# A second attention's probabilities turned by DMA in 16-bit halves instead of by TensorE

## The chip, the cores and the metric

The kernel runs on one core of a Trainium2 chip. The core has engines that run their own instruction streams and meet through semaphores: TensorE (PE, with its weight loads shown apart as PEld), VectorE (DVE), ScalarE (ACT), GpSimd (POOL) and SyncE (SP, which here only issues DMA). SBUF and PSUM have 128 partitions; PSUM has eight banks of 128x512 f32. The metric is device time in microseconds (us).

## The reference, cut to what matters

Two layers, each with gated cross-attention and a gated feed-forward part, over four batches of 256 rows of 256 numbers (1024 rows), with a context of 512 rows for each batch. The change is in the second layer's attention:

```python
q = (hidden_states @ Wq + bq).reshape(b, s, NH, HD).transpose(0, 2, 1, 3)      # 16 heads of 128
k = (encoder_hidden_states @ Wk + bk).reshape(b, se, NKV, HD).transpose(0, 2, 1, 3)   # 4 groups
v = (encoder_hidden_states @ Wv + bv).reshape(b, se, NKV, HD).transpose(0, 2, 1, 3)
q = _rmsnorm(q, qn_w)
k = _rmsnorm(k, kn_w)
scores = jnp.einsum('bhsd,bhed->bhse', q, k) * scale + attention_mask[:, None, :, :]
probs = jax.nn.softmax(scores.astype(jnp.float32), axis=-1)
out = jnp.einsum('bhse,bhed->bhsd', probs, v)
return out.transpose(0, 2, 1, 3).reshape(b, s, NH * HD) @ Wo
```

All of it is in f32. The last feed-forward part rounds its activations and its three weights (gate, up, down) to block floating point with blocks of 32.

## The kernel before, in words

The stages follow one another: keys and queries of the first attention, the first attention itself (with the first feed-forward part woven in), keys and values of the second, the second attention, the last feed-forward part. The order on each engine is written out by hand; semaphores carry the dependences.

The second attention runs over four batches of 16 heads, that is 64 heads n, and each head has two tiles j = 2n and 2n+1 of 128 query rows by 512 keys: 128 tiles. For a head, `queries` (L679) projects the query on PE into bank 0; `query_copies` (L987, L988) on ACT writes the query and its square to SBUF; `query_squares` (L690) sums the squares on PE; `mean_squares` (L1328) on DVE and `query_norm` (L354) on POOL turn the sum into the reciprocal root (a power of -0.5). For a tile, `scores1` (L702) multiplies with the keys into bank 1 or 2; `softmax_max` on DVE scales, adds the mask (L1341) and takes the maximum (L1344); `exps1` on ACT (L996) takes the exponential and its sum; `probabilities` on DVE takes the reciprocal of the sum (L1350) and multiplies (L1351). Then the tile must be turned, since the keys have to lie along the partitions for the next product: `p_columns` (L712) makes four f32 transposes of 128x128 on PE into bank 3 or 4, and `p_copy` (L1006) on ACT copies them to SBUF, into one of two buffers sP, each for one head. `values1` (L723) multiplies with the values into bank 5, `o_copy` (L1015) brings the result to SBUF, and `project1` (L744) adds the head's share of the output product into bank 6, over all 16 heads of a batch.

DVE's loop over tiles u does, in this order: one step of side work, `probabilities(u + 2)`, in odd u `mean_squares(u // 2 + 3)`, and `softmax_max(u + 3)`. The side work is, in tiles 0 to 7 of a batch, the normalization and rounding of the batch before (`input_step`), and in tiles 8 to 28 the rounding of the last part's weights (`weight_step`, 21 steps a batch, seven to a chunk of 512 columns; L1367 to L1389). At the end of a batch DVE adds the output (L1485) to x. The rounded weights are transposed on PE in four of the heads (`weight_columns`, with `weight_copy` at L1022 on ACT).

There are two buffers for scaled scores and two for exponentials: `exps1(j)` waits until tile j-2 has been transposed. SP issues the loads and, in the first attention, one DMA transpose per head of 128x2048 16-bit numbers (L240); in the second attention it has nothing to do, and POOL only the powers.

Of the kernel before, what the change touches and what calls it, by code (L numbers as in the profile page):

```python
# [5 lines left out]
def build_flamingo(nc, x_d, ctxT_d, mask_d, rows_d, cols_d, Wq0_d, Wkv0_d, Wp0_d, w1T_d, w3T_d, w2T_d,  # L6
# [31 lines left out]
    with ctx:  # L38
# [39 lines left out]
        mx_raw = view(raw_at, [NM, MC])  # L78
        mx_q = view(raw_at, [NM, 2 * MC], bf16)
# [15 lines left out]
        rows = view(take(NROW), [NROW])  # L95
# [16 lines left out]

        r1 = take(16640)
# [39 lines left out]
        sP = [view(r2, [SE // P, 2 * P]), view(w0 + 2048, [SE // P, 2 * P])]  # L153
        qT1 = view(w0 + 4096, [4, 2 * P])
        qsq = view(w0 + 3072 + 2048, [2, 2 * P])
        oT1 = view(r2 + 1024, [2, 2 * P])

# [11 lines left out]
        def bank(k, dt=f32):  # L169
# [5 lines left out]
        ld_x, ld_w0, ld_wq0, ld_rows, ld_mx, ld_tern, ld_w1, ld_late = (  # L175
            sem(n) for n in ("ld_x", "ld_w0", "ld_wq0", "ld_rows", "ld_mx", "ld_tern", "ld_w1", "ld_late"))
# [33 lines left out]
        for kb, S, k in [(0, 20, 0), (1, 24, 1)] + [(4 * b + 2 + i, 34 + 32 * b + s0, k) for b in range(NB - 1)  # L210
# [6 lines left out]

        q_mm, q_T, q_ss, q_ms, q_r = (sem(n) for n in ("q_mm", "q_T", "q_ss", "q_ms", "q_r"))
        l_qk, l_s, l_nb, l_ex, l_p, l_tp, l_pt, l_pv, l_o, l_wo, y_used = (
            sem(n) for n in ("l_qk", "l_s", "l_nb", "l_ex", "l_p", "l_tp", "l_pt", "l_pv", "l_o", "l_wo", "y_used"))  # L220
# [7 lines left out]
        @block.sync  # L228
        def _(sp):
            sp.dma_start(Wkv0, Wkv0_d.rearrange("(c p) n -> p c n", p=P)).then_inc(ld_w0, 16)  # L230
            for n in range(4):
                sp.dma_start(ctxT[:, :, n * 512:(n + 1) * 512],
                             ctxT_d[:, n * 512:(n + 1) * 512].rearrange("(c p) t -> p c t", p=P)).then_inc(ld_ctx[n], 16)
            sp.dma_start(Wq0, Wq0_d.rearrange("(c p) n -> p c n", p=P)).then_inc(ld_wq0, 16)

            def dma_transposes(u, h):

                sp.wait_ge(exp_done, u + 1)
                sp.wait_ge(pv_done, u + 1)
                sp.dma_start_transpose(PT_dma[h % 4], e16[:, h % 4, :]).then_inc(dt_done[h % 4], 16)  # L240

            for u in range(NU):
                dma_transposes(u, u)

            sp.wait_ge(pv_done, 4 + NU)
            sp.wait_ge(exp_done, NU)
            sp.dma_start(Wq1, Wq1_d.rearrange("(c p) n -> p c n", p=P)).then_inc(ld_late, 16)
            sp.dma_start(Wo1, Wo1_d.rearrange("(h p) n -> p h n", p=P)).then_inc(ld_late, 16)
            out_v = out_d.rearrange("(t p) d -> p t d", p=P)

            sp.wait_ge(ct_y, NB)
            flat = mx_raw.rearrange("p i c -> p (i c)")
            for i, (w, k) in enumerate(((Wg_d, 8), (Wu_d, 8), (Wd_d, 2))):
                sp.dma_start(flat[:, i * 2048:(i + 1) * 2048].rearrange("p (k d) -> p k d", k=k),
                             w.rearrange("(k p) d -> p k d", p=P)).then_inc(ld_mx, 16)
            for t in range(NT):
                sp.wait_ge(f_out, t + 1)
                sp.dma_start(out_v[:, t:t + 1, :], x[:, t:t + 1, :]).then_inc(s_out, 16)
            sp.wait_ge(s_out, 16 * NT)
# [3 lines left out]
        def _(po):  # L263
# [96 lines left out]

            for n in range(3):
                query_norm(n)
            for n in range(NB * H1):
                if n % H1 == 1 and n > H1:
                    input_norm(n // H1 - 1)
                if n + 3 < NB * H1:
                    query_norm(n + 3)
# [14 lines left out]
        def _(pe):  # L382
# [322 lines left out]
            def p_columns(j):  # L705
                if j >= NU1:
                    return
                pe.wait_ge(l_p, j + 1)
                if j >= 2:
                    pe.wait_ge(l_pt, j - 1)  # L710
                for k in range(SE // P):
                    last = nc.tensor.transpose(bank(3 + j % 2)[:, k * P:(k + 1) * P], sE[:, j % 2, k * P:(k + 1) * P], idf)  # L712
                last.then_inc(l_tp, 1)

            def values1(n):

                pe.wait_ge(l_pt, 2 * n + 2)
                if n:

                    pe.wait_ge(l_o, n)  # L720
                b, g = n // H1, n % H1 // 4
                for k in range(SE // P):
                    last = nc.tensor.matmul(bank(5)[:, 0:2 * P], v1[:, b * (SE // P) + k, g * HD1:(g + 1) * HD1], sP[n % 2][:, k, :],  # L723
                                            start=(k == 0), stop=(k == SE // P - 1))
                last.then_inc(l_pv, 1)

            def weight_columns(i, bk):
                pe.wait_ge(mx_done, NM // 3 * (i // 2 + 1))
                if 1 <= i < 4:
                    pe.wait_ge(f_wTs, i)  # L730
                for k in range(8):

                    f = (i // 2) * 2048 + (k * D + (i % 2) * P if i < 4 else (i % 2) * INT + k * P)
                    last = nc.tensor.transpose(bank(bk, bf16)[:, k * P:(k + 1) * P], mx_q[:, f // MC, f % MC:f % MC + P], idb)
                last.then_inc(f_wT, 1)

            def project1(n):
                b, h = n // H1, n % H1
                pe.wait_ge(l_o, n + 1)
                if h == 0 and b:  # L740

                    pe.wait_ge(y_used, 2 * b)
                for a in range(2):
                    nc.tensor.matmul(bank(6)[:, a * D:(a + 1) * D], oT1[:, n % 2, a * P:(a + 1) * P], Wo1[:, h, :],  # L744
                                     start=(h == 0 and a == 0), stop=(h == H1 - 1), skip_group_check=True).then_inc(l_wo, 1)
# [8 lines left out]
            p_columns(0)  # L754
            query_squares(2)
            scores1(2)
            p_columns(1)
            for n in range(NH):
                scores1(2 * n + 3)
                queries(n + 3)  # L760
                values1(n)
                p_columns(2 * n + 2)
                scores1(2 * n + 4)
                query_squares(n + 3)
                p_columns(2 * n + 3)
                if n in weights_at:
                    weight_columns(weights_at[n], 7)
                project1(n)
# [3 lines left out]
            pe.wait_ge(l_pt, NU1)  # L772
# [49 lines left out]
        def _(act):  # L822
# [167 lines left out]
            def exps1(j):  # L990
                if j >= NU1:
                    return
                act.wait_ge(l_nb, j + 1)
                if j >= 2:
                    act.wait_ge(l_tp, j - 1)
                nc.scalar.activation(sE[:, j % 2, :], sS[:, j % 2, :], ACT.Exp, bias=st[:, 260 + j % 4:261 + j % 4],  # L996
                                     accum_out=st[:, 264 + j % 4:265 + j % 4]).then_inc(l_ex, 1)

            def p_copy(j):
# [3 lines left out]
                act.wait_ge(l_tp, j + 1)  # L1003
                if n >= 2:
                    act.wait_ge(l_pv, n - 1)
                nc.scalar.activation(sP[n % 2][:, :, a * P:(a + 1) * P], bank(3 + j % 2).rearrange("p (k n) -> p k n", k=SE // P),  # L1006
                                     ACT.Copy).then_inc(l_pt, 1)

            def o_copy(n):
# [5 lines left out]
                nc.scalar.activation(oT1[:, n % 2, :], bank(5)[:, 0:2 * P], ACT.Identity,  # L1015
# [13 lines left out]
            p_copy(0)  # L1029
            exps1(2)  # L1030
            p_copy(1)
            for n in range(NH):
                query_copies(n + 3)
                exps1(2 * n + 3)
                o_copy(n)
                p_copy(2 * n + 2)
                exps1(2 * n + 4)
                p_copy(2 * n + 3)
# [37 lines left out]
        def _(dve):  # L1076
# [380 lines left out]
            def weight_step(step, b):  # L1457
# [3 lines left out]
                at = bass.ds(n, 1)  # L1461
                mx_step(step, mx_raw[:, at, :].rearrange("p a c -> p (a c)"), mx_q[:, at, 0:MC].rearrange("p a c -> p (a c)"),
                        1, 6.0, mx_done, None)


            NI, NW = 8, 7 * NM // NB
            assert NI + NW <= NJ

            for b in range(NB):
                for j in range(NJ):  # L1470
                    if j < NI:
                        if b:
                            input_step(j, b - 1)
                    elif j < NI + NW:
                        if b == 0 and j == NI:
                            dve.wait_ge(ld_mx, 48)
                        weight_step(j - NI, b)
                    u = NJ * b + j
                    probabilities(u + 2)
                    if j % 2 == 1:  # L1480
                        mean_squares(u // 2 + 3)
                    softmax_max(u + 3)
                for a in range(2):
                    dve.wait_ge(l_wo, NJ * (b + 1))
                    V.scalar_tensor_tensor(out=x[:, 2 * b + a, :], in0=bank(6)[:, a * D:(a + 1) * D], scalar=st[:, 6:7], in1=x[:, 2 * b + a, :],  # L1485
                                           op0=ALU.mult, op1=ALU.add).then_inc(y_used, 1)
                dve.wait_ge(y_used, 2 * b + 2)
                dve.wait_ge(mx_done, (NM // NB) * (b + 1))
                if b:
                    dve.wait_ge(f_qa, b)  # L1490

# [77 lines left out]
```

## Time and profile before

| | us |
|---|---|
| median of 3 runs | 1084.28 (1084.24 to 1085.32) |
| the profiled execution | 1085.33 |
| its span, first to last instruction | 1083.3 |
| PE busy | 912.4 (84%) |
| DVE busy | 854.1 (79%) |
| ACT busy | 644.2 (59%) |
| POOL busy | 171.6 (16%) |
| mean granted TensorE clock | 0.909 of 2.4 GHz |

Busy times are sums over the whole span, and the stages have different limits; what bounds one stage is read from that stage alone. A group is named by its line (L702 is line 702 of the kernel before), engine and operation.

### The profile page before, as it was taken

To read this page: it belongs to the slowest core of one execution; us is meant where nothing else is said; L and a number is where in the kernel's file an instruction comes from. 1 tells how busy PE (TensorE), PEld (TensorE's weight loads), DVE (VectorE), ACT (ScalarE), POOL (GpSimd) and SP (SyncE) were. 2 spreads that over 40 slices of the span, in tenths; PEclk is the share of its full clock that TensorE was granted. 3 is DMA by queue.
4 is the path that set the end of the run, shared out by engine and by line. 5 is a ranking of instruction groups with operands and counts; after the bars stand their busy time and mean duration, and the time that the engine had idled before them with its cause. 6 is when DMAs were issued, how large, how long until landed. Compare 5 with 4: busy or idle time off the path is not lost.

```text
span 1083.3 us, 16579 instructions
## 1 busy us (share of the span) xinstructions
PE 912.4 (84%) x5789; PEld 603.4 (56%) x5842; DVE 854.1 (79%) x1701; ACT 644.2 (59%) x1064; POOL 171.6 (16%) x291
## 2 busy tenths in 40 slices
PE   4687767778887887877896999999999999999765
PEld 3554223345454544444554777777777777777433
DVE  5545999999999998995653688788878887888696
ACT  0776666777867885883342555555555555665433
POOL 6530111101100110111231011111111111111022
PEclk9998556688988997898998999999999999999988
DMA  4400999999999997999003000000000000000000
GB/s 155 170 1 1 158 172 163 174 177 172 183 173 161 184 182 150 175 182 241 6 1 116 1 1 1 2 0 2 1 1 1 1 1 1 1 2 1 0 13 27
DMA packets 277682, 85.37 MB, mean 79 GB/s; under 512 B 266848, under 2 KB 274272, under 8 KB 277344
## 3 DMA queue, kind: packets, MB, share of 16 engines
q1 hardware_dynamic: 273712, 78.40, 38.6%
q10 hardware_dynamic: 3888, 5.91, 1.6%
q8 instruction: 47, 0.77, 0.3%
q14 instruction: 35, 0.29, 0.1%
HBM read 16.14 MB, written 1.05 MB: 16 GB/s over the span
## 4 chain that ended last, share of the span: by engine, by line
PE 50%; DVE 32%; issue 9%; ACT 5%; POOL 2%; DMA 1%; ACTq 0%; DVEq 0%; POOLq 0%; SPq 0%
DVE arena L1189 24%; PE PS L723 11%; PE PS L702 10%; PE PS L712 5%; PE PS L679 5%; PE PS L744 5%; PE PS L644 3%; ACT arena L843 2%; PE PS L690 2%; PE PS L499 2%; PE PS L543 1%; DMA arena<-in_x 1%; PE PS L571 1%; POOL arena L376 1%; PE PS L637 1%
## 5 line engine op out<-in xcount | busy, mean ns | idle before, releaser
L1189 DVE TENSOR_SCALAR_CACHE_REDUCE arena<-PS,arena 128x1024 f32<-128x1024 f32 x256 | 330.4, 1312 | 24.1 <-PE PS L499 7.8
L916 ACT ACTIVATE arena<-arena 128x2048 int16<-128x2048 f32 x128 | 256.3, 2002 | 100.6 <-POOL arena L317 100.0
L499 PE MATMUL PS<-arena 128*128 128x512 bf16 x463 | 177.9, 465 | 87.5 <-DVE arena L1189 82.9
L996 ACT ACTIVATE arena<-arena 128x512 f32<-128x512 f32 x128 | 92.6, 724 | 171.3 <-DVE arena L1344 171.1
L702 PE MATMUL PS<-arena 128*128 128x512 f32 x256 | 132.0, 597 | 0.0
L723 PE MATMUL PS<-arena 128*128 128x256 f32 x512 | 127.2, 390 | 1.5 <-ACT arena L1006 1.5
L499 PEld LDWEIGHTS PS<-arena 128*128 128x128 bf16 x512 | 34.5, 103 | 159.5 <-DVE arena L1189 149.6
L723 PEld LDWEIGHTS PS<-arena 128*128 128x128 f32 x512 | 92.5, 189 | 31.4 <-ACT arena L1006 20.3
L354 POOL TENSOR_TENSOR arena<-arena 128x2 f32<-128x2 f32 x64 | 44.5, 696 | 379.9 <-DVE arena L1328 379.9
L512 PEld LDWEIGHTS PS<-arena 128*128 128x128 f16 x2048 | 74.2, 100 | 46.3 <-issue 21.5
L1341 DVE SCALAR_TENSOR_TENSOR arena<-PS,arena 128x512 f32<-128x512 f32 x128 | 95.8, 749 | 1.8 <-POOL arena L354 0.8
L1344 DVE TENSOR_REDUCE arena<-arena 128x1 f32<-128x512 f32 x128 | 87.8, 686 | 4.4
L317 POOL TENSOR_TENSOR arena<-arena 128x1 f32<-128x1 f32 x128 | 31.0, 242 | 376.8 <-DVE arena L1189 376.8
L712 PE MATMUL PS<-arena 128*128 128x128 f32 x512 | 79.2, 277 | 5.4 <-DVE arena L1351 5.3
L1006 ACT ACTIVATE arena<-PS 128x512 f32<-128x512 f32 x128 | 74.4, 582 | 1.6 <-PE PS L712 1.6
L512 PE MATMUL PS<-arena 128*128 128x16 bf16 x2048 | 72.4, 171 | 3.3 <-DMA arena<-arena 3.3
L712 PEld LDWEIGHTS PS<-arena 128*128 128x128 f32 x512 | 63.6, 151 | 14.5 <-DVE arena L1351 7.9
L679 PEld LDWEIGHTS PS<-arena 128*128 128x128 f32 x256 | 49.1, 193 | 35.1 <-issue 30.8
L679 PE MATMUL PS<-arena 128*128 128x256 f32 x256 | 67.6, 387 | 1.1 <-ACT arena L921 0.9
L744 PE MATMUL PS<-arena 128*128 128x256 f32 x256 | 66.2, 381 | 0.6 <-ACT arena L1015 0.6
L1351 DVE TENSOR_SCALAR arena<-arena 128x512 f32<-128x512 f32 x128 | 62.5, 488 | 4.7 <-DVE arena L1350 0.2
L690 PEld LDWEIGHTS PS<-arena 128*128 128x128 f32 x256 | 39.2, 194 | 32.0 <-issue 29.6
(176 smaller groups left out, 1308.9 us busy)
## 6 DMA issues: line engine op xcount, KB each, us to landing
arena<-in_ctxT SPq DMA_DIRECT2D x4, 512.0 KB, 10.7
arena<-arena SPq DMA_TRANSPOSE x128, 4.5
arena<-in_Wq SPq DMA_DIRECT2D x1, 2048.0 KB, 7.6
arena<-in_Wo SPq DMA_DIRECT2D x1, 2048.0 KB, 13.7
arena<-in_x ACTq DMA_DIRECT2D x1, 1024.0 KB, 9.7
arena<-in_Wg SPq DMA_DIRECT2D x1, 1024.0 KB, 5.6
arena<-in_Wu SPq DMA_DIRECT2D x1, 1024.0 KB, 8.2
arena<-in_Wd SPq DMA_DIRECT2D x1, 1024.0 KB, 10.1
```

The costliest lines, as they stand in the source:

```text
L499: last = nc.tensor.matmul(bank(2 * half + n), QT[:, u, :], kT[:, (u % H0) // 2, half * 1024 + n * 512:half * 1024 + (n + 1) * 512], start= ...
L512: last = nc.tensor.matmul(bank(6 + half)[:, at:at + HD0], PT[u % 4][:, kb, :], v0[:, kb, at:at + HD0], start=(kb == 0), stop=(kb == NK - 1))
L679: last = nc.tensor.matmul(bank(0)[:, 0:2 * P], Wq1[:, c, h * HD1:(h + 1) * HD1], xqT[:, b, c, :], start=(c == 0), stop=(c == NC - 1))
L702: nc.tensor.matmul(bank(1 + a), qT1[:, n % 4, a * P:(a + 1) * P], k1T[:, g, b * SE:(b + 1) * SE], start=True, stop=True).then_inc(l_qk, 1)
L712: last = nc.tensor.transpose(bank(3 + j % 2)[:, k * P:(k + 1) * P], sE[:, j % 2, k * P:(k + 1) * P], idf)
L723: last = nc.tensor.matmul(bank(5)[:, 0:2 * P], v1[:, b * (SE // P) + k, g * HD1:(g + 1) * HD1], sP[n % 2][:, k, :], start=(k == 0), stop=( ...
L744: nc.tensor.matmul(bank(6)[:, a * D:(a + 1) * D], oT1[:, n % 2, a * P:(a + 1) * P], Wo1[:, h, :], start=(h == 0 and a == 0), stop=(h == H1 ...
L916: nc.scalar.activation(e16[:, u % 4, :], nS[:, u % 2, :], ACT.Exp, bias=nb1[:, u % 2:u % 2 + 1], scale=-1.0, accum_out=sA[:, u:u + 1]).the ...
L996: nc.scalar.activation(sE[:, j % 2, :], sS[:, j % 2, :], ACT.Exp, bias=st[:, 260 + j % 4:261 + j % 4], accum_out=st[:, 264 + j % 4:265 + j ...
L1189: V.tensor_scalar(nS[:, u % 2, half * 1024:(half + 1) * 1024], PS[:, 2 * half:2 * half + 2, :].rearrange("p a b -> p (a b)"), nsq[:, u:u + ...
L1341: V.scalar_tensor_tensor(out=sS[:, j % 2, :], in0=bank(1 + j % 2), scalar=st[:, k:k + 1], in1=mask[:, a, :], op0=ALU.mult, op1=ALU.add).th ...
L1344: V.tensor_reduce(st[:, 260 + j % 4:261 + j % 4], sS[:, j % 2, :], AX.X, ALU.max, negate=True).then_inc(l_nb, 1)
```

## The change

In the second attention the tile is turned by DMA. A DMA transpose takes 16-bit elements, so the f32 tile is first taken apart into its two 16-bit halves: POOL copies them into two planes (`split`), SP issues one DMA transpose of 128x1024 16-bit numbers, and ACT puts the halves together in sP (`join`). There are three buffers on each side of the transpose. The four transposes on PE, the copy out of PSUM and their semaphore are gone. `values1` alternates between banks 4 and 5, `project1` between banks 6 and 3 by batch.

The order on the engines is moved. PE computes scores six and seven tiles ahead of the values instead of three and four, and queries four heads ahead instead of three. The mean of squares of a head is taken in even u instead of the odd u before it, so one tile later. `o_copy` stands ahead of the first join of a head. The output of a batch is added in tile 7 of the next batch, with `input_step` behind it, and the weight steps take the tiles around these. The weights' buffers are packed closer, and the third weight matrix (down) is loaded ahead of the transpose of tile 64, when the first half of the other two has been rounded.

```diff
@@ SP
-            for i, (w, k) in enumerate(((Wg_d, 8), (Wu_d, 8), (Wd_d, 2))):
-                sp.dma_start(flat[:, i * 2048:(i + 1) * 2048].rearrange("p (k d) -> p k d", k=k),
+            for i, w in enumerate((Wg_d, Wu_d)):
+                sp.dma_start(mx_flat[:, i * 2048:(i + 1) * 2048].rearrange("p (k d) -> p k d", k=8),
                              w.rearrange("(k p) d -> p k d", p=P)).then_inc(ld_mx, 16)
+            for j in range(NB * NJ):
+                if j == 2 * NJ:
+                    sp.wait_ge(mx_done, 6)
+                    sp.dma_start(mx_flat[:, 1024:3072].rearrange("p (k d) -> p k d", k=2),
+                                 Wd_d.rearrange("(k p) d -> p k d", p=P)).then_inc(ld_wd, 16)
+                sp.wait_ge(l_sp, j + 1)
+                if j >= NP:
+                    sp.wait_ge(l_pt, j - NP + 1)
+                sp.dma_start_transpose(TP_dma[j % NP], EP_dma[j % NP]).then_inc(pt_done[j % NP], 16)
@@ POOL
+            def split(j):
...
+                po.wait_ge(l_p, j + 1)
+                if j >= NP:
+                    po.wait_ge(pt_done[j % NP], 16 * (j // NP))
+                po.tensor_copy(EP[j % NP], sE[:, j % 2, :].bitcast(i16).rearrange("p (c i) -> p i c", i=2)).then_inc(l_sp, 1)
...
             for n in range(NB * H1):
-                if n % H1 == 1 and n > H1:
+                split(2 * n + 5)
+                if n % H1 == 2 and n > H1:
                     input_norm(n // H1 - 1)
-                if n + 3 < NB * H1:
-                    query_norm(n + 3)
+                split(2 * n + 6)
+                if n + 4 < NB * H1:
+                    query_norm(n + 4)
@@ PE
             for n in range(NH):
-                scores1(2 * n + 3)
-                queries(n + 3)
+                scores1(2 * n + 6)
+                queries(n + 4)
                 values1(n)
-                p_columns(2 * n + 2)
-                scores1(2 * n + 4)
-                query_squares(n + 3)
-                p_columns(2 * n + 3)
+                scores1(2 * n + 7)
+                query_squares(n + 4)
                 if n in weights_at:
                     weight_columns(weights_at[n], 7)
                 project1(n)
@@ ACT
-            def p_copy(j):
+            def join(j):
...
-                act.wait_ge(l_tp, j + 1)
+                act.wait_ge(pt_done[j % NP], 16 * (j // NP + 1))
                 if n >= 2:
                     act.wait_ge(l_pv, n - 1)
-                nc.scalar.activation(sP[n % 2][:, :, a * P:(a + 1) * P], bank(3 + j % 2).rearrange("p (k n) -> p k n", k=SE // P),
-                                     ACT.Copy).then_inc(l_pt, 1)
+                nc.scalar.activation(sP_halves[n % 2][:, :, a * P:(a + 1) * P, :].rearrange("p k q i -> p i k q"),
+                                     TP[j % NP].rearrange("p i (k q) -> p i k q", k=SE // P), ACT.Copy).then_inc(l_pt, 1)
...
             for n in range(NH):
-                query_copies(n + 3)
-                exps1(2 * n + 3)
+                query_copies(n + 4)
+                exps1(2 * n + 6)
                 o_copy(n)
-                p_copy(2 * n + 2)
-                exps1(2 * n + 4)
-                p_copy(2 * n + 3)
+                join(2 * n + 3)
+                exps1(2 * n + 7)
+                join(2 * n + 4)
                 if n in weights_at:
                     weight_copy(weights_at[n], 7)
@@ DVE
             for b in range(NB):
                 for j in range(NJ):
...
+                    elif j < Y_AT:
+                        weight_step(j, b)
+                    elif j < Y_AT + NI:
+                        if j == Y_AT:
+                            outputs_added(b - 1)
+                        input_step(j - Y_AT, b - 1)
...
                     probabilities(u + 2)
-                    if j % 2 == 1:
-                        mean_squares(u // 2 + 3)
+                    if u % 2 == 0 and u:
+                        mean_squares(u // 2 + 2)
                     softmax_max(u + 3)
```

## Rows read from the trace of the kernel before

**Rows 1.** One window: us; PE, PEld, DVE, ACT, POOL busy (instructions); clock; DMA.
```profile
597.90:1012.16 414.26, 412.06 (x2009) 307.30 (x2008) 331.63 (x750) 238.09 (x560) 44.45 (x64) 1.00 0.00 1
```

**Rows 2.** Chain of waits in one head: start, us, what.
```profile
640.31 0.44 PE PS L712 x4
...
641.95 0.49 PE PS L712 x4
```

**Rows 3.** Timeline of one head: start, us, engine, line, operation, [idle before, releaser].
```profile
641.98 0.16 DVE L1328 TENSOR_SCALAR arena<-PS 128x2 f32<-128x2 f32 x1 [0.40 <-PE PS L690]
642.09 0.75 DVE L1341 SCALAR_TENSOR_TENSOR arena<-PS,arena 128x512 f32<-128x512 f32 x1
...
642.88 0.69 DVE L1344 TENSOR_REDUCE arena<-arena 128x1 f32<-128x512 f32 x1
...
643.48 0.42 DVE L1387 TENSOR_SCALAR arena<-arena 128x512 f32<-128x512 f32 x1
...
643.60 0.72 ACT L996 ACTIVATE arena<-arena 128x512 f32<-128x512 f32 x1 [1.96 <-DVE arena L1344]
643.93 0.69 DVE L1389 TENSOR_TENSOR arena<-arena 128x512 bf16<-128x512 f32 x1
...
644.54 0.16 DVE L1350 RECIPROCAL arena<-arena 128x1 f32<-128x1 f32 x1
644.74 0.49 DVE L1351 TENSOR_SCALAR arena<-arena 128x512 f32<-128x512 f32 x1
...
645.14 0.74 DVE L1341 SCALAR_TENSOR_TENSOR arena<-PS,arena 128x512 f32<-128x512 f32 x1
```

**Rows 4.** Timeline of DVE behind a batch boundary.
```profile
705.47 0.75 DVE L1341 SCALAR_TENSOR_TENSOR arena<-PS,arena 128x512 f32<-128x512 f32 x1
...
711.56 0.75 DVE L1341 SCALAR_TENSOR_TENSOR arena<-PS,arena 128x512 f32<-128x512 f32 x1
```

**Rows 5.** Groups of POOL's instructions: count, busy us, mean ns, idle before.
```profile
L354 POOL TENSOR_TENSOR arena<-arena 128x2 f32<-128x2 f32 x64 | 44.5, 696 | 379.9 <-DVE arena L1328 379.9
...
L376 POOL TENSOR_TENSOR arena<-arena 128x1024 bf16<-128x1024 bf16 x8 | 15.1, 1892 | 37.9 <-DVE arena L1418 37.9
...
L271 POOL MEMSET arena<- 128x1024 f32 x1 | 1.0, 951 | 0.0
...
L275 POOL TENSOR_SCALAR_AFFINE_SELECT arena<-arena 128x128 f32<-128x128 f32 x1 | 0.3, 282 | 0.0
...
L264 POOL MEMSET arena<- 128x128 f32 x1 | 0.2, 204 | 0.3 <-POOLq L1559 0.3
```

**Rows 6.** Timeline of POOL and DVE at two places of other stages.
```profile
28.97 0.69 DVE L1122 TENSOR_TENSOR arena<-arena 128x512 f32<-128x512 int16 x1 [0.85 <-POOL arena L303]
29.01 1.60 POOL L301 TENSOR_TENSOR arena<-arena 128x512 f32<-128x512 f32 x1
...
1031.22 1.89 POOL L376 TENSOR_TENSOR arena<-arena 128x1024 bf16<-128x1024 bf16 x1 [7.67 <-DVE arena L1418]
1031.26 1.88 DVE L1414 TENSOR_SCALAR arena<-arena 128x16 f32<-128x16 f32 x1
```

**Rows 7.** Two lines of the kernel: durations in ns, min/median/max.
```profile
L301 POOL TENSOR_TENSOR arena<-arena x8: 1090/1600/1622, 25.3 to 59.3; 128x512 f32<-128x512 f32 x8
...
L1414 DVE TENSOR_SCALAR arena<-arena x12: 176/182/1884, 716.9 to 1072.0; 128x32 f32<-128x32 f32 x8, 128x16 f32<-128x16 f32 x4
```

**Rows 8.** The line of the first attention's 128 DMA transposes, 128x2048 each.
```profile
DMA to landing us min/median/max: 4.2/4.5/6.5
```

**Rows 9.** Groups of ACT's instructions: count, busy us, mean ns, idle before.
```profile
L916 ACT ACTIVATE arena<-arena 128x2048 int16<-128x2048 f32 x128 | 256.3, 2002 | 100.6 <-POOL arena L317 100.0
...
L987 ACT ACTIVATE arena<-PS,arena 128x256 f32<-128x256 f32 x64 | 30.3, 474 | 17.5 <-PE PS L679 17.5
...
L1022 ACT ACTIVATE arena<-PS 128x1024 bf16<-128x1024 bf16 x6 | 6.0, 1015 | 1.0 <-PE PS L734 1.0
```

**Rows 10.** Timeline of DVE behind the last head.
```profile
1020.33 0.88 DVE L1485 SCALAR_TENSOR_TENSOR arena<-PS,arena 128x256 f32<-128x256 f32 x2 [5.14 <-PE PS L744]
```

## What the change will do to the time

> **What bounds the kernel now.** I read the busy share of the second attention first, then the chain of waits inside one head, then the timeline of the same head engine by engine. From the fourth tile's scores to the last tile's the stage lasts 414.26 us, PE is busy for 412.06 of them and the granted clock is 1.00, the level of 2.4 GHz [rows 1]. That is 124 tiles, 62 heads, 6.68 us a head. Inside a head the chain lies on PE throughout; the two groups of transposes (L712) that the change takes away hold it for 0.44 and 0.49 us [rows 2]. So PE needs 6.68 - 0.93 = 5.75 us a head afterwards, and the question is what comes next.
>
> Next is a ring between DVE and ACT. DVE's program holds, per tile, a step of side work ("filler": weight or input rounding), then reciprocal and multiplication of tile j, then score scaling and maximum of tile j+1; the exponential of j+1 on ACT must end before the next reciprocal. In [rows 3]: scaling at 642.09, maximum 642.88, exponential 643.60, reciprocal 644.54, multiplication 644.74, next scaling 645.14: 3.05 us. The two filler operations (0.42 and 0.69) lie inside the 1.66 us between maximum and reciprocal. The other tile of the head was held up: the mean of squares (L1328) sat 0.40 us for PE [rows 3]. Where nothing held it, after a batch boundary, two tiles took from 705.47 to 711.56, that is 6.09 us with the mean of squares in it [rows 4]. Twice 3.05 with the mean's own 0.11 (641.98 to 642.09) gives 6.21. I take 6.14 a head between these. It is shorter than PE's present 6.68 and longer than PE's 5.75 to come, so the ring becomes the bound.
>
> **The change part by part.** Times are made against the profiled execution, 1085.33 us (span 1083.3); it stands 1.05 above the median of the runs, 1084.28.
>
> *Transposes off PE, means of squares a tile later, two banks for the values and for the output sums.* These free PE and remove the 0.40 us wait: the squares now reach DVE a tile earlier than it asks. 62 x (6.68 - 6.14) = **-33.5 us** (-29 to -37 by the two ends).
>
> *Split on POOL.* It is new: one copy of 128x1024 16-bit halves per tile, 128 of them, issued when the multiplication ends (0.49 us after its start, and I allow 0.05 for the signal). No row shows a POOL copy with one input. From below: a fill of the same count, no input, 0.951 us. From above: a two-input operation of the same count, 1.892. Between: at 128 elements a one-input operation (affine select) took 0.282 against the fill's 0.204, and 0.951 times that ratio is 1.31; halving the two-input time, as if each read set the pace, gives 0.95 [rows 5]. I take 1.1, between the last two. POOL's load is then 2 x 1.1 + 0.70 (the pow of L354, [rows 5]) = 2.9 of 6.14 us: not a bound in itself. The queue on POOL: the pow of a head now stands behind a split. Measured from the multiplication's start it ends at 0.54 + 1.1 + 0.05 + 0.70 = 2.39; the scaling that needs it comes at about 3.5. Free up to a split of 2.2 us.
>
> What it costs DVE is another matter. POOL and DVE hold each other up: beside a POOL operation of 1.89 us a DVE operation that has a median of 0.18 took 1.88, ending with it; and POOL's L301 took 1.60 where it started into a DVE operation with two SBUF inputs (L1122), 1.09 at its shortest [rows 6, 7]. The maximum has one input and the scaling takes one of its two from PSUM: I charge them nothing. Most fillers are of the kinds in these rows. The Trainium skill (SBUF — State Buffer, "Who interferes with whom") states the same as an exclusive lock of a shared port pair: fast-mode DVE operations and, against a POOL read, those with two SBUF inputs wait for the whole POOL instruction. By that rule, too, the fillers are exposed.
>
> Sum for a split of 1.1, from the multiplication's start, with the steps of [rows 3]: scaling at 0.40 + 0.11 = 0.51, filler 1.39 later at 1.90, reciprocal due 2.43 after the scaling at 2.94 (an operation may overlap the one ahead by 0.08). In the half of the tiles where the pow follows, POOL is free only at 2.39. A filler of one operation (0.68; L1389's 0.69 in [rows 3]) then ends 0.05 late, two of 0.42 (0.88 with their gap) 0.25, the pair of 0.42 and 0.69 (1.12) 0.49; over a rounding chunk's seven steps, six of them exposed (four of about 0.68, one of each pair), 0.93 us. Each of the 7 steps occurs 12 times, half of them here: 6 x 0.93 = 5.6, with the input steps **+6 us**. In the other half POOL is free at 1.64, before the filler wants it: nothing.
>
> *DMA transposes on SP, 128 of half the size.* In the first attention those of 128x2048 landed in 4.2 to 6.5 us [rows 8]. The join of tile j comes right behind the exponential of j+3, some 8 us after the split: hidden, even at 6.5. If it weren't, the join would wait at the head of ACT's queue with the next exponential behind it, and the ring with that. The SP queue holds a later load of the third weight matrix ahead of tile 64; what it delays fits in the same slack. Behind SP's waits stand only later transposes and, after the last, the output stores.
>
> *Join on ACT in place of the copy from PSUM.* 128x1024 halves: from below 1.01 (128x1024 from PSUM), from above 2.002 (a 2048-wide 16-bit result from SBUF) [rows 9]; by its count it is nearest the first, I take 1.05. ACT per head: two exponentials of 0.72 and their accumulator reads 1.6 ([rows 3]), two joins 2.1, two query copies of 0.47 that overlap 0.85, value copy the same as one of these ([rows 9]): 5.0 of 6.14. Behind the odd exponential stand join and query copies, 0.81 + 1.05 + 0.85 = 2.7 of 3.1: covered. In the four heads that also carry a weight copy (1.01, [rows 9]) it is 3.7: 4 x 0.65 = **+2.6**.
>
> *Output added seven tiles into the next batch.* Its two additions (0.88 together, [rows 10]) stand ahead of a filler that fills the cover: 3 x 0.9 = **+2.7**. Its wait for PE is long met there.
>
> *Fill and drain.* At the start the fourth tile's scores now stand behind a fourth query and its squares: **+1** (0 to 1). At the end, from the last scaling (1012.16) to the last addition (1020.33) is 8.2 us [rows 1, 10]. Now: 3.1 to the end of the multiplication, split 1.1, landing about 3 for half the size (up to 4.5), join 1.05, values 2.0, copy 0.5, output 1.1, signals 0.6: 12.5, so **+4.3** (up to 6).
>
> Sum: -33.5 + 6 + 2.6 + 2.7 + 1 + 4.3 = -16.9, hence 1068.4 for such an execution and about 1067 for the median.
>
> **Rivals.** *A slow split (the other side).* The place is POOL, the mechanism the mutual blocking above. At 1.31 us the same sum over the fillers gives 14 instead of 6: 1075. At 1.65, 29: 1090. At the two-input 1.89, about 50: 1111. It decides from about 1.55 us on. For it: no row shows a copy, and 16-bit strided input may be slow; against it: fill and half of two inputs agree on 0.95. The Trainium skill (GPSIMD Engine Reference, "Performance pitfalls for Q7 kernels") has about 1.9 cycles an element for short-strided reads, an estimate of 1.7 us here, and by it the kernel would be slower at some 1092; no row decides it.
>
> *A slow join.* At 2.0 us ACT needs 1.6 + 4.0 + 0.85 + 0.45 = 6.9 a head, over 6.68: 62 x 0.25 + 7 of the other terms that stay = +22, 1106. Against: no 1024-wide row is above 1.02.
>
> *The change doesn't do what it says.* The ring doesn't shorten, because the joins wait for DMA or the means of squares still wait for PE; the period stays near 6.68 and drain and fill are added: 1090. Against: landings would have to exceed 8 us, and the squares are ready in time: the query copies end 2.7 us after the odd exponential starts, PE's squares take about 1 us from there or from the scores ahead of them, and DVE asks at 3.07 + 1.5 = 4.6. I put that slack at 0.2 to 0.9 us; it is thin, which is what speaks for this rival.
>
> **How the numbers follow.** A difference under 0.2% (2 us) counts as none; the runs of this kernel spread by 0.1%. Forecast with a split up to 1.2: 0.55, own range 1060 to 1076. Split 1.2 to 1.5: 0.11, 1071 to 1082. About even: 0.05. Slow split: 0.16, 1086 to 1111. Slow join: 0.05. Ring not freed: 0.08. Faster 0.66, same 0.05, slower 0.29. The range from 1059 (no blocking at all, split 0.95) to 1094 takes in the first three, the unfreed ring and the nearer part of the slow split, about 0.8.
>
> **What would show it.** Right: about 6.1 to 6.3 us a head, DVE's scaling 3.05 to 3.1 apart, PE busy under 95%, L1328 without a wait, POOL copies of about 1.1. Blocking: longer means for fillers such as L1389 or L1387 than 0.69 and 0.42, in even tiles only. Wrong: POOL copies of 1.6 or more, joins well over 1.05, ACT or DVE waiting for DMA, or a granted clock that falls because PE now has gaps.

## The result, and the profile after

| us | before | after |
|---|---|---|
| median of 5 runs on one chip | 1085.32 (1084.24 to 1087.42) | 1059.35 (1054.07 to 1059.75) |
| the profiled execution | 1085.33 | 1054.07 |
| its span | 1083.3 | 1052.0 |

The ratio is 0.9748, 95% interval 0.9730 to 0.9767: 26.0 us faster by the medians, where the forecast had 17. On the forecast's 1084.28 it gives 1057.0, 10 us under the forecast and 2 us under the lower end of its range. The profiled execution of the changed kernel is some 5 us below its other runs. Its second attention began 4.4 us sooner (first score scaling at 584.30 us against 588.72 before), ahead of everything that the change touches. In another profile of the same kernel (experiment e1: 1059.6) that scaling came at 589.02, and the stage behind it ran alike. So 4.4 of the 31.3 us between the two profiled executions are not the change.

Lines are those of the changed kernel from here on: score scaling L1378 (L1341 before), maximum L1381, exponential L1028, reciprocal L1387, multiplication L1388, means of squares L1365, power L380, split L393, DMA transpose L281, join L1038, copy of the output sums L1047, output product L776.

The stage from the fourth tile's scaling to the last tile's, as in [rows 1] (us; PE, PEld, DVE, ACT, POOL busy and instructions; clock; DMA share; GB/s), changed kernel:

```profile
593.72:976.11 382.39, 358.03 (x1489) 264.80 (x1488) 322.98 (x749) 321.26 (x557) 171.44 (x187) 0.99 0.47 89
```

It lasts 382.39 us where it lasted 414.26, 6.17 us a head instead of 6.68. PE was busy for all but 2.2 us of it and now is for 94%; the granted clock stays at 0.99, the level of 2.4 GHz, in spite of the gaps. The engines' shares of the whole span, changed kernel:

```profile
PE 862.6 (82%) x5330; PEld 558.1 (53%) x5330; DVE 845.0 (80%) x1701; ACT 732.3 (70%) x1064; POOL 305.3 (29%) x419
```

In the chain of waits inside a head (start, us, what) PE held [rows 2]. Of the changed kernel's chain these are the longest pieces of one tile; not one is PE's:

```profile
697.29 0.17 DVE arena L1387
...
697.53 0.36 issue
697.89 0.15 DVE arena L1365
698.04 0.67 DVE arena L1378
...
698.74 0.70 DVE arena L1381
...
699.57 0.52 issue
700.09 0.20 ACT arena L1028
...
700.37 0.17 DVE arena L1387
```

That is the ring: scaling, maximum, exponential with its accumulator read, reciprocal, multiplication, next scaling. L1365 sits in it without waiting, where it waited 0.40 us before [rows 3]. Scalings stand 3.01 and 3.09 us apart by turns, 6.10 a head.

The new operations and the side steps, groups of the changed kernel from 605 to 970 us (count | busy, mean ns | idle before, releaser); POOL and ACT first, then DVE:

```profile
L393 POOL COPY arena<-arena 128x1024 int16<-128x1024 int16 x118 | 122.7, 1040 | 196.0 <-DVE arena L1388 196.0
L380 POOL TENSOR_TENSOR arena<-arena 128x2 f32<-128x2 f32 x59 | 42.3, 716 | 0.0
```

```profile
L1038 ACT ACTIVATE arena<-arena 128x1024 int16<-128x1024 int16 x119 | 160.6, 1349 | 0.0
```

```profile
L1421 DVE SCALAR_TENSOR_TENSOR arena<-arena 128x512 f32<-128x512 f32 x23 | 15.6, 680 | 0.0
...
L1365 DVE TENSOR_SCALAR arena<-PS 128x2 f32<-128x2 f32 x60 | 9.1, 152 | 0.7 <-PE PS L732 0.7
L1412 DVE TENSOR_TENSOR arena<-arena 128x512 f32<-128x512 f32 x12 | 8.2, 681 | 0.0
...
L1417 DVE TENSOR_SCALAR arena<-arena 128x512 int32<-128x512 int32 x12 | 5.0, 417 | 0.0
```

The split takes 1.04 us, the join 1.35 us and never waits for the DMA in this stretch. The side steps have the lengths that they had before: 0.68 and 0.42 us. One line of the DMA transposes tells how long they take:

```profile
DMA to landing us min/median/max: 3.0/3.0/4.8
```

Why the side steps are not held up is seen in an even tile, where the forecast had charged for it (timeline of the changed kernel, POOL and DVE):

```profile
704.33 1.04 POOL L393 COPY arena<-arena 128x1024 int16<-128x1024 int16 x1 [2.17 <-DVE arena L1388]
...
705.02 0.69 DVE L1381 TENSOR_REDUCE arena<-arena 128x1 f32<-128x512 f32 x1
705.33 0.70 POOL L380 TENSOR_TENSOR arena<-arena 128x2 f32<-128x2 f32 x1
...
705.63 0.68 DVE L1421 SCALAR_TENSOR_TENSOR arena<-arena 128x512 f32<-128x512 f32 x1
```

The copy ends at 705.37, ahead of the side step. The power is still under way when the side step starts, and the side step takes its usual 0.68. A copy in its place does hold DVE, as one spot of the fill shows, where a multiplication that usually takes 0.49 us took 0.90 and ended 0.29 us behind the copy:

```profile
591.13 1.04 POOL L393 COPY arena<-arena 128x1024 int16<-128x1024 int16 x1 [1.17 <-DVE arena L1388]
...
591.56 0.90 DVE L1388 TENSOR_SCALAR arena<-arena 128x512 f32<-128x512 f32 x1
```

### The profile page after: what moved, and what is told of

Same layout as the page of the kernel before. It is cut to its first block, busy times and chain, and to the rows that moved or that the text cites. A ratio compares the mean times of both kernels' runs of the same rounds, so it can differ in the third digit from the quotient of the medians.

```text
span 1052.0 us, 15985 instructions
## 1 busy us (share of the span) xinstructions
PE 862.6 (82%) x5330; PEld 558.1 (53%) x5330; DVE 845.0 (80%) x1701; ACT 732.3 (70%) x1064; POOL 305.3 (29%) x419
## 3 DMA queue, kind: packets, MB, share of 16 engines
HBM read 16.14 MB, written 1.05 MB: 16 GB/s over the span
## 4 chain that ended last, share of the span: by engine, by line
DVE 54%; issue 20%; PE 13%; ACT 8%; POOL 2%; DMA 2%; ACTq 1%; DVEq 0%; POOLq 0%; SPq 0%
DVE arena L1226 26%; DVE arena L1378 8%; DVE arena L1381 8%; PE PS L686 3%; ACT arena L1028 3%; ACT arena L875 2%; DVE arena L1387 2%; DMA arena<-in_x 1%; PE PS L585 1%; DVE arena L1365 1%; PE PS L541 1%; DVE arena L1426 1%; DMA arena<-arena 1%; POOL arena L418 1%; PE PS L446 1%
## 5 line engine op out<-in xcount | busy, mean ns | idle before, releaser
L541 PE MATMUL PS<-arena 128*128 128x512 bf16 x512 | 181.2, 441 | 84.1 <-DVE arena L1226 81.0
L393 POOL COPY arena<-arena 128x1024 int16<-128x1024 int16 x128 | 133.1, 1040 | 211.3 <-DVE arena L1388 211.2
L1038 ACT ACTIVATE arena<-arena 128x1024 int16<-128x1024 int16 x128 | 172.5, 1348 | 0.5 <-DMA arena<-arena 0.5
L1028 ACT ACTIVATE arena<-arena 128x512 f32<-128x512 f32 x128 | 92.4, 722 | 68.7 <-DVE arena L1381 68.7
L755 PE MATMUL PS<-arena 128*128 128x256 f32 x512 | 122.8, 383 | 0.9 <-ACT arena L1038 0.7
L755 PEld LDWEIGHTS PS<-arena 128*128 128x128 f32 x512 | 98.2, 192 | 16.2 <-ACT arena L1038 2.4
L1378 DVE SCALAR_TENSOR_TENSOR arena<-PS,arena 128x512 f32<-128x512 f32 x128 | 95.2, 743 | 2.1 <-PE PS L744 1.3
L776 PE MATMUL PS<-arena 128*128 128x256 f32 x256 | 72.3, 405 | 23.5 <-ACT arena L1047 23.5
L1381 DVE TENSOR_REDUCE arena<-arena 128x1 f32<-128x512 f32 x128 | 87.8, 686 | 4.4
L721 PE MATMUL PS<-arena 128*128 128x256 f32 x256 | 68.8, 393 | 1.8 <-DVE arena L1365 0.9
L721 PEld LDWEIGHTS PS<-arena 128*128 128x128 f32 x256 | 49.9, 196 | 36.4 <-issue 30.2
L1388 DVE TENSOR_SCALAR arena<-arena 128x512 f32<-128x512 f32 x128 | 62.7, 489 | 4.7 <-DVE arena L1387 0.2
L776 PEld LDWEIGHTS PS<-arena 128*128 128x128 f32 x256 | 43.3, 189 | 33.8 <-ACT arena L1047 30.4
L1387 DVE RECIPROCAL arena<-arena 128x1 f32<-128x1 f32 x128 | 20.8, 163 | 48.8 <-ACT arena L1028 48.3
L732 PEld LDWEIGHTS PS<-arena 128*128 128x128 f32 x256 | 38.9, 195 | 37.5 <-ACT arena L1020 21.6
```

Of the source, the lines that this page charges most:

```text
L393: po.tensor_copy(EP[j % NP], sE[:, j % 2, :].bitcast(i16).rearrange("p (c i) -> p i c", i=2)).then_inc(l_sp, 1)
L541: last = nc.tensor.matmul(bank(2 * half + n), QT[:, u, :], kT[:, (u % H0) // 2, half * 1024 + n * 512:half * 1024 + (n + 1) * 512], start= ...
L721: last = nc.tensor.matmul(bank(0)[:, 0:2 * P], Wq1[:, c, h * HD1:(h + 1) * HD1], xqT[:, b, c, :], start=(c == 0), stop=(c == NC - 1))
L755: last = nc.tensor.matmul(bank(4 + n % 2)[:, 0:2 * P], v1[:, b * (SE // P) + k, g * HD1:(g + 1) * HD1], sP[n % 2][:, k, :], start=(k == 0) ...
L1038: nc.scalar.activation(sP_halves[n % 2][:, :, a * P:(a + 1) * P, :].rearrange("p k q i -> p i k q"), TP[j % NP].rearrange("p i (k q) -> p ...
L1378: V.scalar_tensor_tensor(out=sS[:, j % 2, :], in0=bank(1 + j % 2), scalar=st[:, k:k + 1], in1=mask[:, a, :], op0=ALU.mult, op1=ALU.add).th ...
```

## The experiments

There are seven experiments, e1 to e4 on one chip beside 7 runs of the kernel before (median 1084.82), e5 to e7 on another beside 11 (1085.98). All ratios are to the kernel before; the changed kernel's own is 0.9748.

**e1, the changed kernel again**, to have its spread and a second profile.

> The changed kernel once more, unaltered, for a second profile. My reading of its first profile: scaling to scaling takes 3.01 and 3.09 us alternately, so 6.10 a head, against 6.68 before; the mutual blocking that I charged with 6 us does not occur. If so, the same spacings come back here whatever the total. The first profile was 5 us shorter than the other four runs; its second attention started 4.4 us earlier than in the kernel before, and I expect that part to vary, not the stage that was changed. Rival: the spacings differ from profile to profile, and then the gain of 26 us is partly chance.

Measured 1057.58 us, ratio 0.9755 (0.9715 to 0.9795). Fourth to last scaling 600.04 to 981.61, 381.6 us; gaps 3.01 and 3.09 again. The stage is the same in both profiles.

**e2, the copy on POOL made twice**: is the copy the thing that holds up DVE?

```diff
-                po.tensor_copy(EP[j % NP], ...).then_inc(l_sp, 1)
+                po.tensor_copy(EP[j % NP], ...).then_inc(l_s0, 1)
+                po.wait_ge(l_s0, j + 1)
+                po.tensor_copy(EP[j % NP], ...).then_inc(l_sp, 1)
```

> The POOL copy of each tile is done twice, the second after the first, so that POOL reads and writes from about 0.55 to 2.7 us behind the start of DVE's multiplication instead of 0.55 to 1.6. Theory A (a POOL copy holds up DVE operations in fast mode or with two SBUF inputs for its whole length, and costs nothing now only because it ends before the side work begins): side work starting at 1.8 to 1.9 waits until 2.7, delays of 0.4 to 0.9 us in six of seven weight steps, together +35 to +45 us on the changed kernel, about 1095 to 1105, and longer durations of those lines. Rival B (side work is not held up by a copy at all, as it was not by the pow): the queue on POOL still meets its due time, +0 to +3 us.

Measured 1099.76 us, ratio 1.0152 (1.0124 to 1.0181): 40.5 us more from the fourth to the last scaling than e1 (422.1 against 381.6), 3.40 a tile on average. The same side steps in e2's trace (its lines are two higher), from 605 to 1000 us, same columns:

```profile
L1423 DVE SCALAR_TENSOR_TENSOR arena<-arena 128x512 f32<-128x512 f32 x22 | 29.9, 1358 | 0.0
...
L1414 DVE TENSOR_TENSOR arena<-arena 128x512 f32<-128x512 f32 x11 | 15.6, 1422 | 0.0
L1419 DVE TENSOR_SCALAR arena<-arena 128x512 int32<-128x512 int32 x11 | 11.7, 1063 | 0.0
...
L1408 DVE TENSOR_SCALAR arena<-arena 128x16 int32<-128x16 int32 x11 | 9.0, 814 | 0.0
```

```profile
L380 POOL TENSOR_TENSOR arena<-arena 128x2 f32<-128x2 f32 x58 | 55.8, 962 | 0.0
```

0.68 became 1.36, 0.42 became 1.06, and 0.17 became 0.81. So a copy that reaches into the side steps holds these up. Not all kinds are held: the side step that is a maximum over blocks (L1406 here) starts inside a copy and takes 0.68 as before, and its tiles take 3.09 and 3.23. Tiles without a side step take 3.02 and 3.16. The maximum of the scores (0.686 in both) and the scaling from PSUM (0.743 and 0.745) are not lengthened. The rival "slow split" was a real mechanism at the wrong size of copy.

**e3, work put back on PE**: eight f32 transposes into an idle bank in each of the first 43 heads, as many as the change took away.

```diff
+            def idle_columns(n):
+                if n < 43:
+                    for k in range(SE // P):
+                        nc.tensor.transpose(bank(7)[:, k * P:(k + 1) * P], idf, idf)
...
                 values1(n)
+                idle_columns(n)
                 scores1(2 * n + 7)
                 query_squares(n + 4)
+                idle_columns(n)
```

> In heads 0 to 42 PE does eight f32 transposes of a constant into an idle bank, at the two places where it turned the tiles before; nothing waits for them. Theory A (the transposes' 0.93 us on PE were what held a head at 6.64 to 6.68): PE then needs about 5.5 + 0.93 = 6.45 a head, more than the ring's 6.10, and those 43 heads take 6.4 to 6.7 us while the later heads take 6.1: +13 to +24 us. Rival B (the gain came from the waits that went away, PE's load was never the point): the heads stay at 6.10 to 6.15, +0 to +2 us.

Measured 1072.88 us, ratio 0.9892 (0.9858 to 0.9925): some 15 us of the gain gone. Loaded heads take 3.02 + 3.42 = 6.44 us, the later ones 6.10. The chain inside a loaded head is PE alone again, with the idle transposes (L772) in it:

```profile
699.99 0.43 PE PS L755 x2
700.43 0.44 PE PS L772 x4
700.86 0.86 PE PS L744 x2
701.72 0.34 PE PS L732 x4
702.06 0.50 PE PS L772 x4
702.56 0.86 PE PS L781 x4
703.42 0.86 PE PS L744 x2
704.28 0.86 PE PS L721 x4
```

So PE's load was most of what the change relieved. The transposes' 0.94 us a head here cost only 0.34, since the ring hides the first 0.6; PE's own work without them is 6.44 - 0.94 = 5.50.

The loaded heads don't come back to the 6.64 us of a usual head before. The other 0.20 us is no transpose: in the kernel before, PE's weight loads for the values product waited for ACT's copy of the turned tile, as in this line of its timeline, and the eight products held the chain for 1.93 us (at 645.03), where e3's hold it for 1.73 (at 705.15).

```profile
704.75 1.60 PEld L723 LDWEIGHTS PS<-arena 128*128 128x128 f32 x8 [0.33 <-ACT arena L1006]
```

**e4, the ring loosened**: DVE takes reciprocal and multiplication one tile later, so that a whole further tile's work lies between an exponential and its reciprocal; POOL's order is moved to fit.

```diff
             softmax_max(2)
-            probabilities(1)
...
-                    probabilities(u + 2)
+                    probabilities(u + 1)
...
             split(3)
-            split(4)
             query_norm(3)
+            split(4)
             for n in range(NB * H1):
-                split(2 * n + 5)
                 if n % H1 == 2 and n > H1:
                     input_norm(n // H1 - 1)
-                split(2 * n + 6)
+                split(2 * n + 5)
                 if n + 4 < NB * H1:
                     query_norm(n + 4)
+                split(2 * n + 6)
```

> DVE multiplies tile u+1 instead of u+2 in its loop, so that a whole tile of other work lies between an exponential and the reciprocal that needs it; POOL's pow of a head moves ahead of the second split. Theory A (the ring of DVE and ACT, with the exponential's time inside it, bounds the changed kernel at 6.10 a head): the exponential drops out, and the next bound is PE's 5.5 to 5.75: -20 to -35 us, 1025 to 1040. Rival B (something else stands just behind, as ACT's order or the joins' wait for DMA, which loses a tile of lead): -5 us or less, or slower.

Measured 1035.55 us (1035.19 to 1037.86), ratio 0.9563 (0.9531 to 0.9595): 22 us under e1, and faster than both kernels. Its stage, columns as in [rows 1]:

```profile
599.13:956.39 357.26, 350.69 (x1489) 261.99 (x1489) 325.50 (x749) 318.55 (x557) 172.27 (x187) 0.99 0.50 94
```

5.76 us a head, with PE busy for 98% of it: PE is the main bound again. From 605 to 950 us some 63% of the chain lies on PE, and nearly all the rest on DVE, ACT and the time between their instructions. The power's move is not what gained the time, as in the changed kernel's trace the scaling waited for a power only once, 0.8 us in all. That the ring of DVE and ACT set the changed kernel's pace is shown by this run.

**e5, two more powers a head on POOL**, placed where side steps start inside them: does a power hold up DVE?

```diff
                 split(2 * n + 5)
...
+                if n:
+                    po.wait_ge(p_x, 2 * n)
+                po.tensor_tensor(st[:, 180:182], ones[:, 0:2], st[:, 128:130], op=ALU.pow).then_inc(p_x, 1)
                 split(2 * n + 6)
                 if n + 4 < NB * H1:
                     query_norm(n + 4)
+                po.wait_ge(p_x, 2 * n + 1)
+                po.tensor_tensor(st[:, 180:182], ones[:, 0:2], st[:, 128:130], op=ALU.pow).then_inc(p_x, 1)
```

> Two more powers of 128x2 per head are put on POOL, to a column that nobody reads: one ahead of the even tile's split (so right behind the odd tile's), one behind the head's own power. From the changed kernel's trace: an odd tile's split ends at 702.16 us, the extra power would lie at about 702.2 to 702.9, and DVE's side step of that tile starts at 702.36, inside it. Theory A (a power of 0.70 us does not hold DVE up, only the copy does; the forecast's fault was to count the power as a block): side steps keep their lengths (0.68, 0.42, 0.43 us), scalings stay 3.01 and 3.09 us apart, ratio to the kernel before 0.971 to 0.980, as the changed kernel. Rival B (a power holds DVE for its whole length, and the changed kernel only hid it): side steps that start inside one end behind it, at about 703.6 where the reciprocal is due at 703.39, so +0.3 to +0.5 us in some 48 of 62 heads: +15 to +25 us, ratio 0.988 to 1.0, and mean lengths of the side steps up by 0.2 us or more.

Measured 1057.62 us, ratio 0.9743 (0.9728 to 0.9757), the changed kernel's. Gaps 3.01 and 3.09; the side steps (same stretch) are not lengthened:

```profile
L1426 DVE SCALAR_TENSOR_TENSOR arena<-arena 128x512 f32<-128x512 f32 x22 | 15.0, 681 | 0.0
...
L1417 DVE TENSOR_TENSOR arena<-arena 128x512 f32<-128x512 f32 x12 | 8.2, 682 | 0.0
...
L1422 DVE TENSOR_SCALAR arena<-arena 128x512 int32<-128x512 int32 x11 | 4.6, 417 | 0.0
```

One of the added powers and the side step that starts inside it (timeline of e5):

```profile
706.89 0.70 POOL L409 TENSOR_TENSOR arena<-arena 128x2 f32<-128x2 f32 x1
707.13 0.68 DVE L1426 SCALAR_TENSOR_TENSOR arena<-arena 128x512 f32<-128x512 f32 x1
```

All 24 instances of this side step (L1426) in the second attention start inside a power, and each of them takes 0.68. A power of 0.7 us on 128x2 holds no side step up. Rival B fell.

The trace of the kernel before has the same at two places of an earlier stage, where an operation with two SBUF inputs starts inside a power and takes its usual 0.68 to 0.69 (L1297, median 0.682); this is one of them:

```profile
509.01 0.70 POOL L331 TENSOR_TENSOR arena<-arena 128x2 f32<-128x2 f32 x1
509.07 0.69 DVE L1297 TENSOR_TENSOR arena<-arena 128x512 f32<-128x512 f32 x1 [0.53 <-POOL arena L345]
```

**e6, the means of squares put back by a tile** (that part of the change undone).

```diff
-                    if u % 2 == 0 and u:
-                        mean_squares(u // 2 + 2)
+                    if j % 2 == 1:
+                        mean_squares(u // 2 + 3)
```

> The means of squares are put back to the odd tile, one tile earlier, with all else as in the changed kernel. Theory A (with the joins ahead of the query copies on ACT the squares are ready only in time for the later place): the query copies end some 2.2 us after the odd exponential, PE's squares 0.3 to 0.5 later, and DVE would ask 0.65 us after that exponential, so it waits about 1.9 to 2.4 us in every head: 62 heads, +115 to +150 us over the changed kernel, 1175 to 1210 us. Rival B (the place of the means is indifferent, the wait is absorbed by the slack of the ring): 0 to +10 us.

Measured 1301.89 us, ratio 1.1993 (1.1975 to 1.2011): the wait is there, but it costs 244 us, not 115 to 150. L1365 waits 4.0 to 4.1 us in most heads (3.9 on average), and gaps between scalings are mostly 3.02 and 7.22. PE then stands still for 2.88 us, and what follows runs at a lower clock (timeline of DVE and PE, and two windows: us; PE, PEld, DVE, ACT, POOL busy; clock; DMA):

```profile
806.36 0.16 DVE L1365 TENSOR_SCALAR arena<-PS 128x2 f32<-128x2 f32 x1 [4.08 <-PE PS L732]
...
809.20 2.07 PE L776 MATMUL PS<-arena 128*128 128x256 f32 x4 [2.88 <-ACT arena L1047]
```

```profile
809.20:811.27 2.07, 2.07 (x5) 1.71 (x6) 1.98 (x5) 1.48 (x2) 1.64 (x2) 0.50 0.00 0
...
805.12:806.33 1.21, 1.20 (x7) 0.63 (x5) 0.00 (x0) 0.00 (x0) 0.00 (x0) 1.00 0.67 126
```

Ahead of the gap the granted clock is 1.00, behind it 0.50, the level of 1.2 GHz: the output product takes 2.07 us instead of 1.13, and the next scores 1.71 instead of 1.02. These two are 1.6 us of a head, some 100 of the 244; they lie on the chain that leads back to L1365, so the gap lengthens the wait that makes it. The rest by this reckoning, some 145 us or 2.3 us a head, lies within the expected 1.9 to 2.4; no run has the wait without the fall of the clock. Theory A's mechanism held; its size left out the clock.

**e7, the copy of the output sums put behind the join** (that part undone).

```diff
-                o_copy(n)
                 join(2 * n + 3)
+                o_copy(n)
```

> ACT's copy of the output sums is put behind the join (it is 0.46 us, the join 1.35), all else as in the changed kernel. Theory A (PE waits for this copy at the end of its loop over heads, and all that PE has after it, scores, queries, values, squares, is 1.35 us later): first scores have 1.36 us of slack at DVE and just hold, the second scores come about 0.3 late and the squares about 0.8 late: +0.8 to +1.5 us a head, +50 to +95 us, 1107 to 1155 us. Rival B (indifferent, as ACT and PE both have gaps in every head): 0 to +10 us.

Measured 1079.31 us, ratio 0.9937 (0.9914 to 0.9960): 20 us over the changed kernel, more than rival B's 10 and under half of theory A's least. In most of the stage every second head is late by 0.6 us (gaps 3.02, 3.71, 3.02, 3.09), not every head. In the late ones the squares are (timeline of e7):

```profile
749.62 0.16 DVE L1365 TENSOR_SCALAR arena<-PS 128x2 f32<-128x2 f32 x1 [0.60 <-PE PS L732]
```

So the place of the copy matters, through the squares as theory A had it. Why the head after a late one is on time was not tried.

## Why the prediction was right and wrong

The direction and the change of bound held: PE was the bound, the ring of DVE and ACT became it. The size did not; the gain was underrated by a third, most of it by one term, the mutual blocking, whose mechanism was wrong for the power. In numbers, from the gaps of the changed kernel's profile:

| term | forecast | measured |
|---|---|---|
| ring, 62 heads | -33.5 | -36.0 (6.10 a head) |
| POOL and DVE hold each other up | +6 | 0 |
| four weight heads | +2.6 | +2.1 (gaps of 3.60 for 3.09) |
| output added in the next batch | +2.7 | +1.6 (3 gaps of 3.56 for 3.02) |
| other gaps of the stage | 0 | +0.4 (the remainder to -31.9) |
| fill | +1 | +0.2 (first to fourth scaling 9.42 for 9.18; 11.02 in e1's profile, so +1.8 there) |
| drain | +4.3 | +5.2 (last scaling to the addition of the output, L1508, 13.4, for 8.2) |
| sum | -16.9 | -26.5 |

The part behind the second attention came out 0.5 us shorter, so 27.0 in all; the medians say 26.0.

*What PE left.* Right: taking eight transposes off PE was worth it up to the ring and no further. e3 put them back and got PE's chain; e4 loosened the ring and got 5.76 us a head, where the forecast had read 5.75 off PE's own work. That these two agree so closely is partly luck: the 5.75 counts as work the 0.20 us that PE waited for the copy of the turned tile, and by e3 PE's work is 5.50. It didn't matter to the time, as the ring is longer than either.

*The ring.* Right, 6.10 against 6.14: of the two views the choice leaned on, the batch boundary's 6.09 [rows 4] was the better reading, and the mean between it and 6.21 gave 2.5 us away.

*The term that failed: "with the input steps +6 us" of mutual blocking.* The forecast let POOL be busy up to 2.39 us behind the multiplication's start, copy and power together, and made every side step wait for that. The copy's part was right: 1.04 us for the 1.1 taken, over before the side step asks, and by e2 and the spot at 591.56 a copy does hold DVE. The power's part was wrong: it was taken as one more operation of the kind in [rows 6, 7], where POOL operations on 128x512 and more stand in DVE's way or it in theirs, though it reads 128x2. The timeline at 705.33 shows a side step beside a power at its usual length, and e5 shows it with three powers a head; the kernel before had shown it at 509.07, a place that the forecast's rows do not take in. (The sum also takes the reciprocal 2.43 us after the scaling, where [rows 3] have 2.45; with that the term would have been +5.) With the power left out, POOL is free for DVE at 1.64 in every tile, ahead of the filler at 1.90: 0 by the forecast's own sum. The Trainium skill (SBUF — State Buffer, "Who interferes with whom") lets whichever of the two engines issues first keep the shared ports for its whole instruction; the copies agree with that (0.68 became 1.36 in e2), the powers do not (0.68 throughout), and the measurement decides.

*Split.* Right, 1.04 of 1.1; the bound from halves of the two-input time (0.95) was nearest. The estimate of 1.7 us that the forecast made from the Trainium skill (GPSIMD Engine Reference, "Performance pitfalls for Q7 kernels") was far above the 1.04 measured. The slow split as a rival was priced too high as well: some 50 us for 1.89, where e2 paid 40.5 for two copies in a row, 2.14 us from start to end.

*Join.* 1.35 us, not 1.05: inside the bounds (1.01 to 2.0), but nearly a third off. It cost nothing in the ring: ACT is busy for 321 of 382 us, 5.2 a head, and joins overlap what follows by 0.13. It shows in the drain, with a last landing near 4 us where about 3 was taken: the last split ends at 980.25, the last join starts at 984.26.

*Means of squares and copy of the output sums.* The forecast gave the squares 0.2 to 0.9 us of slack and called it thin. The means wait 0.7 us in 60 heads, so it sufficed. e6 and e7 show how thin: without the later place of the means the changed kernel is 216 us slower than the one before, and without the earlier copy it keeps a quarter of its gain.

*Granted clock.* The fall that was named as a way to be wrong did not come (0.99 over the stage); e6 shows a gap of 2.88 us behind which it does come.

## What to carry to other kernels

When an engine that is the bound is relieved, read the loop that comes next off a place where nothing held it, here behind a batch boundary, and look for the one step whose place in the order closes that loop: moving reciprocal and multiplication by one tile (e4) gave nearly as much as the whole change. When two engines are seen to hold each other up, charge for it by the kind and size of operation that the rows show, not for every operation of that engine, and look in the trace for a place where the operation in question already stands beside the other engine's. In e6 a wait on PE cost more than its length, as the granted clock was halved behind it; look at the clock behind the longest gap before summing.

## What the runs showed of the hardware

Which of a POOL and a DVE operation holds the other up depended here on the operation. A power on 128x2 leaves the DVE operations that start beside it at their lengths, but is itself lengthened: 0.70 us alone, 0.75 beside a one-input side step, 0.96 on average in e2 and up to 1.34. A copy of 128x1024 held side steps with one or two inputs in SBUF (e2), while beside the maximum and the scaling that reads PSUM it keeps its 1.04 us and these keep theirs. Whether the difference lies in the power's few numbers, its type or its kind of operation was not tried.

The join from SBUF to SBUF with its output in steps of two halves took ACT 1.35 us for 128x1024, a third more than the copy from PSUM of the same count (1.015, [rows 9]). In e6 the granted clock was 1.00 ahead of 2.88 us without work on PE and 0.50 behind them; in the changed kernel, where PE's gaps in the stretch of a head are up to 0.9 us, it stayed at 0.99.
